# Query and key up-projections issued in pairs on half the TensorE array each, with two reorderings on ScalarE and in the DMA queue

**Profiler page.** How to read it: one execution, slowest core, us unless ns; L and a number is a source line. 1 busy time by engine, 2 the same in 40 slices (tenths; PEclk the granted TensorE clock), 3 DMA queues, 4 the chain that set the end, 5 groups by cost and what they waited for, 6 DMA issues and landing times.

```text
span 1372.6 us, 25020 instructions
## 1 busy us (share of the span) xinstructions
PE 1299.2 (95%) x8776; PEld 640.8 (47%) x8776; DVE 1016.5 (74%) x3141; ACT 795.7 (58%) x1170; POOL 357.3 (26%) x365
## 2 busy tenths in 40 slices
PE   6889989999999999999999999999899999999996
PEld 3234435444554445444554445544455444544455
DVE  4887777877777877867778777778678777868724
ACT  4147655757557576565566575475654656645760
POOL 1300710146001560026301370014600165010203
PEclk9679999999999999999999999999999999999999
DMA  4770596309652286605764087621966137551141
GB/s 124 154 128 32 102 162 137 99 25 166 155 122 62 70 153 144 131 32 117 147 155 111 14 141 170 140 65 54 164 128 137 47 87 151 118 112 33 19 126 44
DMA packets 100492, 146.80 MB, mean 107 GB/s; under 512 B 18067, under 2 KB 55635, under 8 KB 100367
## 3 DMA queue, kind: packets, MB, share of 16 engines
q1 hardware_dynamic: 100367, 145.20, 49.5%
HBM read 101.26 MB, written 34.62 MB: 99 GB/s over the span
## 4 chain that ended last, share of the span: by engine, by line
PE 69%; DVE 15%; ACT 5%; DMA 4%; issue 4%; SPq 2%; POOL 1%; ACTq 0%; DVEq 0%; POOLq 0%
PE sm L1345 15%; PE u L1378 15%; PE st L1362 12%; DVE sm L985 5%; PE sm L1314 4%; PE sm L1272 4%; DVE mx L989 4%; PE sm L1293 4%; PE sm L1319 4%; PE st L1360 3%; ACT xn L857 2%; PE sm L1261 2%; PE sm L1267 2%; ACT prob L880 2%; DVE stats L952 2%
## 5 line engine op out<-in xcount | busy, mean ns | idle before, releaser
L880 ACT ACTIVATE prob<-st 128x1024 f32<-128x1024 f32 (+3 forms) x768 | 583.4, 809 | 325.8 <-PE st L1362 322.3
L985 DVE CUSTOM_DVE_ANT_0 sm<-sm,mask_qk 128x128 f32<-128x128 f32 x992 | 465.7, 513 | 149.5 <-PE sm L1345 145.6
L1345 PE MATMUL sm<-ks,qs 96*128 96x512 bf16 (+3 forms) x1536 | 449.3, 335 | 10.2 <-DVE mx L985 6.2
L1362 PE MATMUL st<-qs,ks 99*128 99x512 bf16 (+3 forms) x1536 | 407.4, 328 | 1.3 <-ACT prob L880 1.1
L989 DVE TENSOR_REDUCE mx<-sm 128x1 f32<-128x512 f32 (+2 forms) x534 | 344.9, 683 | 49.6 <-PE sm L1345 47.3
L1378 PE MATMUL u<-prob,vs 128*32 128x512 f32 (+3 forms) x3072 | 327.2, 499 | 8.5 <-ACT us L868 8.1
L1345 PEld LDWEIGHTS sm<-ks,qs 96*128 96x128 bf16 x1536 | 140.7, 98 | 261.8 <-issue 72.3
L1360 PE MATMUL st<-mask_kq,ident_b 128*128 128x128 bf16 x1024 | 205.3, 221 | 17.2 <-DMA qs<-mrow 11.5
L1362 PEld LDWEIGHTS st<-qs,ks 99*128 99x128 bf16 x1536 | 149.5, 98 | 115.2 <-issue 15.9
L709 POOL TENSOR_TENSOR rstd<-var,half 128x8 f32<-128x8 f32 x14 | 23.0, 1642 | 561.8 <-DVE var L969 561.8
L985 DVE DVE_READ_ACCUMULATOR2_ANT mx<- 128x1 f32 x992 | 137.8, 139 | 0.1
(11 more groups left out here) (146 smaller groups left out, 1038.6 us busy)
## 6 DMA issues: line engine op xcount, KB each, us to landing
qs<-parts_scratch SPq DMA_DIRECT2D x186, 128.0 KB, 4.6
ks<-parts_scratch SPq DMA_DIRECT2D x186, 128.0 KB, 7.3
parts_scratch<-parts SPq DMA_DIRECT2D x30, 768.0 KB, 4.1
w<-L_ffn_W_dram SPq DMA_DIRECT2D x16, 1024.0 KB, 5.3
uc<-us SPq DMA_DIRECT2D x124, 64.0 KB, 2.4
xa<-L_attn_x_dram SPq DMA_DIRECT2D x7, 1024.0 KB, 5.6
w<-L_attn_x_dram SPq DMA_DIRECT2D x7, 1024.0 KB, 5.7
w<-inv_scratch SPq DMA_DIRECT2D x14, 512.0 KB
```

Of the source, the lines that this page charges most:

```text
L880: nc.scalar.activation(prob[:, n % 2, 2 * pair:2 * pair + 2, q0:NQ], st[:, pair, :, q0:NQ], ACT.Exp, scale=SCALE).then_inc(s["exped"], 1)
L985: last = nc.vector.tensor_tensor_reduce(out=scores, in0=scores, in1=mask_qk[:, NQ - w:NQ], scale=1.0, scalar=LOWEST, op0=ALU.add, op1=ALU. ...
L1345: last = mm(bank[:, j * w:(j + 1) * w], qs[0:ROWS, h, qb * P:(qb + 1) * P], ks[0:ROWS, h, k0:k0 + w], start=not masked, stop=True, skip_gr ...
L1362: last = mm(st[:, pair, j, q0:NQ], ks[:, h, kb * P:(kb + 1) * P], qs[:, h, qh * NQ + q0:(qh + 1) * NQ], start=not diagonal, stop=True, ski ...
```

**Timings so far.**

| | before |
|---|---|
| time, median of 3 executions | 1372.61 us (1370.91 to 1373.33) |
| the profiled execution: its own time | 1374.35 us |
| its span | 1372.6 us |
| mean granted TensorE clock | 0.978 of full speed |
| PE (TensorE matmul) busy | 1299.2 us, 95% |
| PEld (TensorE weight load) busy | 640.8 us, 47% |
| DVE (VectorE) busy | 1016.5 us, 74% |
| ACT (ScalarE) busy | 795.7 us, 58% |
| POOL (GpSimd) busy | 357.3 us, 26% |
| chain that ended last: PE, DVE, ACT, DMA, issue | 69%, 15%, 5%, 4%, 4% |

**Reference program.**

```python
mod = (silu(c) @ wmod).reshape(8, 6, 1, 256);  sa, ca, ga, sb, cb, gb = mod[:, 0..5]
ga, gb = sign * maximum(abs, 0.25)
h = layernorm(x) * (1 + ca) + sa
Q = (h @ W_dq) @ W_uq          # 256 -> 64 -> 256, then 16 heads of 16
c_kv = h @ W_dkv
K = c_kv @ W_uk;  V = c_kv @ W_uv
attn = softmax(causal(Q @ K^T / 4))
x = x + ga * ((attn @ V) @ W_o)
h = layernorm(x) * (1 + cb) + sb
x = x + gb * ((h @ W1^T + b1) @ W2^T + b2)     # W1, W2 differ by sequence
```

**Modification.** Four things differ.

- An up-projection of the queries and the one of the keys for the same columns are issued one right behind the other, as two products over 64 partitions each (0 to 63 and 64 to 127), into two banks of the ring. TensorE waits for both banks before the first. The halves of the weight tiles that were zero are neither set nor read.
- The four tasks of a set therefore stand in slots 18, 18, 21, 21 (before 18, 19, 20, 22) and 26, 26, 29, 29 (before 26 to 29). ScalarE copies them one by one as before.
- On ScalarE the copy of the weighted sums (`u_out`) comes ahead of the normalising of that slot (`normalised`), not after it. Both fall in one slot only in slot 28.
- In the DMA queue of the first batch the last maxima (`max_rows(0, 3)`) are issued ahead of the loads of the next batch's second head group (`load_stacks(1, 1)`), not after them. The store of the parts stays behind the loads.

```diff
--- before.py
+++ after.py
@@ -92,11 +92,11 @@
     place("post", (4,), [BIAS])
     place("pre", (10, 11, 13, 14), LN1_T)
     place("pre", (15, 16), DOWN)
-    place("pre", (18, 19, 20, 22), UPS[0])
+    place("pre", (18, 18, 21, 21), UPS[0])
     ATTN_SLOTS = (12, 17, 23, 24)
     NORM_SLOTS = ((7, 8, 9, 10), (26, 27, 28, 29))
     place("post", ATTN_SLOTS, ATTN_OUT)
-    place("pre", (26, 27, 28, 29), UPS[1])
+    place("pre", (26, 26, 29, 29), UPS[1])
     place("post", (30, 31, 32, 34), LN2_T)
     place("post", (35, 36, 37, 38), FFN)
 
@@ -634,11 +634,10 @@
                 store_group(b, 1)
                 if not pre:
                     load_piece(0)
-                if pre:
-                    load_stacks(b + 1, 1)
                 if b == 0:
                     max_rows(b, 3)
                 if pre:
+                    load_stacks(b + 1, 1)
                     store_parts(b + 1, 1)
                 if b > 0:
                     max_rows(b, 3)
@@ -883,14 +882,14 @@
                         if kind == "att" or (kind == "pre" and pre) or (kind == "post" and post):
                             task_out(phase, b, task, b + {"pre": 1, "att": 0, "post": -1}[kind])
 
+                    if n > 0 and steps[n - 1][0] != qh:
+                        u_out(b, g, steps[n - 1][0])
+                    elif n == 0 and g > 0:
+                        u_out(b, g - 1, QH - 1)
                     if pre:
                         normalised(0, b + 1, slot)
                     if post:
                         normalised(1, b - 1, slot)
-                    if n > 0 and steps[n - 1][0] != qh:
-                        u_out(b, g, steps[n - 1][0])
-                    elif n == 0 and g > 0:
-                        u_out(b, g - 1, QH - 1)
                 u_out(b, G - 1, QH - 1)
 
             for task in PROLOGUE:
@@ -907,8 +906,6 @@
         def _(dve):
             dve.sem_inc(s["m_loaded"], 96)
             nc.vector.memset(parts[0:3, 0, 0, :], 1.0).then_inc(s["ones_row"], 1)
-            nc.vector.memset(wuq[DC:2 * DC, :], 0.0).then_inc(s["dve_const"], 1)
-            nc.vector.memset(wuk[0:DC, :], 0.0).then_inc(s["dve_const"], 1)
             nc.vector.memset(wuv[0:DC, :], 0.0).then_inc(s["dve_const"], 1)
 
             dve.wait_ge(s["c_exped"], 1)
@@ -1226,11 +1223,13 @@
             pe.wait_ge(s["pool_const"], 7)
 
             pe.wait_ge(s["mods_done"], 1)
-            pe.wait_ge(s["dve_const"], 3)
+            pe.wait_ge(s["dve_const"], 1)
 
             def task_in(phase, b, task, batch):
 
                 name, i = task[0], task[-1]
+                if name == "up" and task[2] == 1:
+                    return
                 sc_ = scratch(phase, b, task)
                 if not on_side(phase):
                     leave_ring(pe, ("task", b, task))
@@ -1269,8 +1268,15 @@
                     _, t, w, _ = task
                     if phase is prologue and task == UPS[0][0]:
                         pe.wait_ge(s["loaded_w"], 16 * 3)
-                    last = mm(sc_, (wuq, wuk)[w][:, t * P:(t + 1) * P], cqT[:, i * NQ:(i + 1) * NQ],
-                              start=True, stop=True)
+                    other = ("up", t, 1, i)
+                    if not on_side(phase):
+                        leave_ring(pe, ("task", b, other))
+                    elif phase.at[other] >= SIDE_BANKS:
+                        pe.wait_ge(*taken(phase, phase.tasks[phase.at[other] - SIDE_BANKS]))
+                    mm(sc_, wuq[0:DC, t * P:(t + 1) * P], cqT[0:DC, i * NQ:(i + 1) * NQ],
+                       start=True, stop=True).then_inc(s["scratch_ready"], 1)
+                    last = mm(scratch(phase, b, other), wuk[DC:2 * DC, t * P:(t + 1) * P],
+                              cqT[DC:2 * DC, i * NQ:(i + 1) * NQ], start=True, stop=True)
                 elif name == "v":
                     for j in range(2):
                         last = mm(sc_[:, j * D:(j + 1) * D], cqT[:, (2 * i + j) * P:(2 * i + j + 1) * P], wuv[:],
```

**Effect.** Slower: a run takes 1.2% more time than it did.

The change made the kernel slower. It took 1389.2 us (1386.27 to 1393.08, 4 executions), and the kernel before took 1372.97 us beside it: a ratio of 1.0118 with a 95% interval of 1.0092 to 1.0144, about 16 us more.

A forecast was written before the change was run, and what follows sets the result against it. TensorE's own work was taken to bound most slots: 21 us saved, less 8 (ring) and 2 (ScalarE-bound slots), plus 4 (copy of the sums) and 1 (prologue), gives 16 us, hence 1357 us, between 1346 and 1368.

The forecast's parts named there:

- That the halves run side by side: In 28 pairs behind the prologue, each pair costs little over 0.86 us, not 1.72; 0.75 us saved each.
- That the ring would take back only 8 us of the 21 saved, 0.3 us a pair: At the pairs, waiting for two banks and two ScalarE copies in a row costs 0.3 us each, 8 us.
- That TensorE's saving would be the kernel's: On the chain that ended last, TensorE's own work in most slots: taking from it shortens the time, 21 us.
- The copy of the sums ahead of normalising: Seemingly slot 28 of each batch: takes the weighing's wait for the sums, 8.1 us, gaining about 4 us.
- The DMA order: First batch: bears at most on one wait for the maxima's rows, issued well after the loads; nothing counted.
- The way to the other side that was named: At the pairs, halves not side by side and the ring's wait remaining: about 1377 us; chance of slower 0.04.

**Why the prediction was wrong.**

The change was forecast to save 16 us (1357 us, between 1346 and 1368); it cost 16 us (1389.2 us, ratio 1.0118, 1.0092 to 1.0144). The main cause is that a pair does not start until two of the ring's three banks are free. TensorE's busy time fell by 15.1 us (1299.2 to 1284.1), and its idle time grew by 28.4: 17.8 us more ahead of the pairs, in waits for VectorE's maxima, and 7.0 us more behind them, in waits for ScalarE's two copies. With that joint wait replaced by one wait for each half the ratio fell from 1.0118 to 1.0056 (1.0028 to 1.0085), and with the score tiles for the maxima dealt out as before, from 1.0103 (1.0067 to 1.0138) to 1.0019 (0.9994 to 1.0044). So it costs 0.6 to 0.8% of 1373 us, 8 to 12 us, more than two separate waits do; the traces of the changed kernel and of the one with a wait for each half differ by 12.9 us in slots 18 to 23 and 26 to 31 of the six middle batches. (A batch is worked through in 48 slots; a slot is timed from its first exponential on ScalarE to that of the next.)

Two waits are no way out, as they give up the overlap. The second half then started 0.5 to 1.0 us behind the first in 27 of 28 pairs, and TensorE was busy 1300.6 us and idle 74.0: both as in the kernel before. In the changed kernel it was busy 1284.1 and idle 101.8: waiting until both banks were free, so that the halves overlapped, cost 27.8 us of idle time and saved 16.5 us of work. And the kernel before with its full products moved to the pairs' slots, each waiting for its own bank, took 1383.8 us (ratio 1.0077, 1.0052 to 1.0103), no longer than the changed one.

The rest can be laid out as a ladder of kernels, each with one thing more:

| step | ratio to before | step in us |
|---|---|---|
| the two reorderings alone | 0.9985 | -2 |
| and pairs of half products in slots 18, 21, 26, 29, each half with its own wait | 1.0019 | +5 |
| and the maxima dealt out as the new task table says | 1.0056 | +5 |
| and both banks free before the first half | 1.0118 | +9 |

Each ratio is uncertain by some 0.3% (4 us), so the two middle steps are not resolved by the times alone. The third kernel's ten executions lie in two groups, three at 1375.7 to 1377.1 us with a granted clock of 0.980 and 0.981 and seven at 1380.2 to 1387.5 with 0.974 to 0.978, and its ratio is a mixture of both. The traces bear the dealing out (slots 13 to 17 take 4.6 to 5.8 us more in six batches wherever a tile was moved to slot 13, and none where it was not), and the new dealing put alone into the kernel before cost 1.16% (0.86 to 1.46%). The steps are not independent. Under the joint wait the old dealing gave back only 0.15%, and a reason is seen in its trace: in four of the six middle batches TensorE's clock fell to 1.2 GHz (granted 0.50) for 3.4 us, at a wait of 1.51 us in slot 21. That cost 6.2 us. In the changed kernel's profile it happened in none.

Point by point:

- **That the halves run side by side: right.** The pair's two products started in the same 10 ns (133.42 us), both were done in 1.13 us, and 1.06 us lay between their start and the next product, where one full product took 0.86 to 0.96. So a pair saved TensorE 0.7 to 0.9 us against two full products, and 0.75 had been forecast. The Trainium skill, "TensorEngine Tiling (Array Packing)", section "Tiling Modes", has the array as two tiles of 64 rows by 128 columns that work independently; the trace agrees.
- **That the ring would take back only 8 us of the 21 saved, 0.3 us a pair: wrong, and this is the step that failed.** TensorE's idle time grew by 28.4 us, 24.8 of them right at the pairs, about 0.9 us for each of 28. Its wait ahead of the products rose from 7.0 to 24.8 us, and one of 7.0 us for the copies appeared. With a wait for each half nearly all of this idle time goes, and the time saved on TensorE with it.
- **That TensorE's saving would be the kernel's: wrong.** The prediction read the 0.86 us of the old product on the chain of work that ended last as what would be gained. The chain told who ended last with that product there. In slots 17 to 22 of one middle batch, 22.2 us (765.5 to 787.7 us), TensorE was busy 21.76 us and VectorE 17.46, handing back banks all along. In the changed kernel the same slots (775.0 to 797.5 us, 22.5 us) had TensorE busy 20.22 us, VectorE 17.84: 1.5 us less work, and no time gained.
- **Two banks in one slot cost something without the joint wait too.** With separate waits and the maxima dealt out as before, slot 21 took 5.49 us, where it had taken 2.44 without a product in it, while the slots that gave up a product fell by 0.97 (slot 19), 0.86 (20) and 1.89 (22, in five of six batches). Slots 18 to 23 took 21.54 us there, and 21.80 with the second pair in slot 22 instead, against 21.15 without pairs. The halves in slots 18, 21, 22 and 26 started 0.47 to 0.77 us apart and took 1.59 to 1.89 us, little less than two full products one behind the other (1.88 to 2.12).
- **The maxima: left out.** The change did not touch the planner, which deals their score tiles out to the slots, but its input. It counted a pair as two full products (4,096 columns, where TensorE spends a tenth to a quarter more time than for one), and it also saw one up-projection fewer among the slots that prepare the third head group. So it moved tiles into slots 13, 18, 21, 26 and 29. The prediction has no term for it.
- **The copy of the sums ahead of normalising, put at 4 us: right.** Alone with the other reordering it took 4.5 us from slots 26 to 31 of the six middle batches, and in the changed kernel TensorE's wait for that copy went from 8.1 to 0.5 us.
- **The DMA order, put at nothing: right in the sum, wrong in the reason.** The argument was that the loads had been issued long before. They had (168.62 to 174.31 us), but the issues of this stretch took long to land, a median of 11.9 us for the loads of the keys; the rows issued at 180.12 us released TensorE at 188.18. With the loads behind them slot 35 of the first batch was 5.6 us shorter, and slot 42 was 6.5 us longer, where VectorE now waited for the bias row whose load had moved back:

```profile
DVE xn L1119 <- DMA xn<-L_ffn_b_dram: 6.5, 1, 6.5
```

- **The way to the other side that was named** (halves that do not overlap, 1377 us) was not what happened. The halves overlapped and the kernel was slower all the same.

How a pair stalls the engine is seen in slot 21 of a middle batch of the changed kernel (timeline; start us, us):

```profile
792.31 0.27 PE L1286 MATMUL sm<-ident,mx 128*32 128x128 f32 x1
...
792.97 0.47 DVE L982 CUSTOM_DVE_ANT_0 sm<-sm,mask_qk 128x256 f32<-128x256 f32 x1
...
793.64 0.66 PE L1276 MATMUL sm<-cqT,wuq 64*128 64x512 f32 x1 [1.06 <-DVE mx L982]
793.64 0.69 PE L1278 MATMUL sm<-cqT,wuk 64*128 64x512 f32 x1
...
794.83 1.08 ACT L806 ACTIVATE up_f<-sm 128x512 f32<-128x512 f32 x2 [2.96 <-PE sm L1278]
794.87 0.22 PE L1366 MATMUL st<-mask_kq,ident_b 128*128 128x128 bf16 x1
```

The scores of slot 22 stand behind the pair in TensorE's program. The pair needs the bank that VectorE is still reading, so TensorE stands 1.06 us, and these scores, which need no bank of the ring, start only at 794.87. In the kernel before, with no product in this slot, they came right behind the transposition (`ident,mx`), and ScalarE began its exponentials 0.7 us after that, not 3.5 us:

```profile
783.17 0.28 PE L1280 MATMUL sm<-ident,mx 128*32 128x128 f32 x1
...
783.29 0.22 PE L1360 MATMUL st<-mask_kq,ident_b 128*128 128x128 bf16 x1
...
783.89 1.10 ACT L880 ACTIVATE prob<-st 128x512 f32<-128x512 f32 x2 [0.93 <-PE st L1362]
```

Behind the pair the two copies take 1.08 us and give their banks back one after the other. The same page of the Trainium skill says in its section "PSUM Bottleneck" that tiling speeds up TensorE but not the emptying of PSUM. The trace agrees: 0.60 us a copy before, 1.08 us for two now.

What stays open: what a pair would bring if its two banks were free in time. No run gave the ring a fourth bank or made the copies shorter. In the middle batches only slot 29, in the kernels with separate waits and without the six tiles of the new dealing there, had halves that started together unforced. In the one with the maxima dealt out as before it may have helped: its slots 26 to 31 were 6.7 us shorter in six batches, where the reorderings alone gave 4.5, but its slots 18 to 23 were 3.9 us longer. That the 1.0019 is truly above the 0.9985 is likely by the traces and not settled by the times, whose intervals overlap.

**What to carry to other kernels.**

Work taken from an engine that is 95% busy is worth only the slack of the next engine in the same slots: look at what hands back its buffers there before counting the saving. When two operations are to run side by side, count how many buffers of a small ring they take at once. One wait for both buffers stalls the engine, and one wait for each can undo the overlap, so the buffers must be free in time. If a planner reads the table that a change edits, run it for the new table and compare what it moves elsewhere. And when a kernel is slower than its waits explain, look at the granted clock right behind them.

**What the runs showed of the hardware.**

- Float32 products over 64 partitions, one on each half of the array into different banks, overlapped nearly fully when they started together: 1.13 us for both in the timeline, against 1.02 us for one full product over 128 partitions (133.31 us in the kernel before). A half product alone took as long as a full one (0.589 and 0.592 us for each of its two instructions), and two that started 0.99 us apart took 2.12 us.
- TensorE's granted clock fell from 1.00 to 0.50 for 3.4 us at a wait of 1.51 us, before which and with which it had been busy 2.06 of 3.72 us. It happened at that place in four of six batches of the changed kernel with the maxima dealt out as before, and each time cost 1.5 to 1.6 us. In the changed kernel itself, where the wait in the same slot was 1.06 us, it did not happen in these batches.
- Three small DMAs (8 KB each) issued at 180.12 us, behind twelve loads of 128 KB, released TensorE 8.1 us later; its granted clock was 0.50 by then. Issued at 180.50 us ahead of such loads, they released it 3.1 us later (183.60), and the slot was 5.6 us shorter.
